# First half of the q and k weights loaded from the ACT queue, and a new order of work on PE, ACT, DVE and POOL

## The chip, the cores and the metric

One Trainium2 chip, eight cores, one program on all of them. Each core computes one batch row (1024 tokens of width 256), and the cores exchange nothing. The time of a run is that of the slowest core, in device microseconds. Every engine of a core (PE for matmuls, ACT, DVE, POOL, and SP, which only issues DMAs) works through its own list of instructions in order and waits on semaphores for the others.

## The reference

For each batch row `x` (1024 x 256), in float32:

```python
qkv = rms_norm(x) @ w_qkv.T;  q, k, v = split(qkv, 3)        # 256 columns each
q, k = rms_norm(q), rms_norm(k)
w = exp(k);  kv = cumsum(w * v);  w = cumsum(w)               # running sums over the 1024 tokens
y = sigmoid(q) * kv / (w + 1e-6)
u, g = split(y @ w_swiglu.T, 2)                               # 256 + 256
x1 = layernorm(x + (x + (u * silu(g)) @ w_out.T))
gate, up = x1 @ (w_gate/127).T, x1 @ (w_up/127).T             # hidden width 768
out = layernorm(x1 + (x1 + (silu(gate) * up) @ (w_down/127).T))
```

## The kernel before

The 1024 tokens are worked on as eight tiles of 128 rows (`n`), in four groups of two tiles (`g` = 0 to 3). A product of float32 values is made of three float16 matmuls: each operand is split into a high part (a cast) and a low part (the rest), and high by high, low by high and high by low are added in PSUM. So most stages come in pairs, `..._hi_part` on ACT or DVE and `..._lo_part` on DVE or POOL.

A group passes through these stages on PE: `stage_qk` (q and k of one tile, six matmuls of 512 columns), `stage_v` (v of both tiles, twelve of 256), `stage_t_w`, `stage_t_kv`, `stage_t_q` (transposes of exp(k), of its product with v and of tanh(q/2), four each), `stage_b_first`, `stage_b_gate`, `stage_b_up` (the products with `w_swiglu`; the first needs `y_h`, the other two also `y_l`), `stage_c` (with `w_out`; its low part needs `p_l`), `stage_x` (transposes of x1), `stage_d_gate` and `stage_d_up` (three steps `k` of 256 hidden rows each for a group), `stage_e_high` and `stage_e_low` (with `w_down`). The running sums are two scans on DVE (`scan_w`, `scan_kv`); DVE then takes a reciprocal of the first for each half of the width (`reciprocal_w`) and forms `numerator`; POOL multiplies them (`y_product`, two halves of a group), ACT casts the result to `y_h` (`y_hi_part`) and POOL forms `y_l` (`y_lo_part`). The factors of the norms of q and k come from POOL too (`x_epsilons`, `rx_power`, `rqk_tiles`), from sums of squares that ACT makes (`x_squares`, `qk_squares`).

The first group is special. Its x comes in as two tiles of 128 KB (`load_first_x`), which PE transposes itself (`first_xT_part`), between matmuls on zeros that fill the wait (`keep_warm`). Then `first_qk(t, c)` multiplies tile `t` with chunk `c` of the q and k weights. Chunk 0 (rows 0 to 127 of the transposed weights, 256 KB, `qk0`) and chunk 1 (`qk1`) have a DMA and a semaphore each; ACT scales and casts a chunk (`qk_hi_part`), DVE forms its low part (`qk_lo_part`).

Nothing is scheduled at run time: the order of the calls at the end of each engine's block is the order in which it works. SP's queue carries, in this order, the two tiles of x, `qk0`, `qk1`, `v`, then transposed x and x of groups 1 to 3, `w_swiglu` and `w_out`; POOL's queue carries the gate, up and down weights, each issued at its place between POOL's computing (`load_gate`, `load_up`, `load_down`). ACT's queue carries one store at the end. PSUM has eight banks; the tables `QK_BANKS` to `LAST_F_BANKS` say which stage writes which, and the bare `pe.wait_ge` lines between stages keep PE from overwriting a bank that is still read.

Of the kernel before, what the change touches and what calls it, by code (L numbers as in the profile page):

```python
# [38 lines left out]
XT_BANKS = (0, 1)  # L39
QK_BANKS = (0, 1, 3, 5, 0, 2, 6, 5)  # L40
V_BANKS = (2, 1, 1, 7)
W_BANKS = (4, 3, 2, 3)
KV_BANKS = (1, 1, 1, 7)
TQ_BANKS = (4, 3, 0, 1)
G_BANKS = (4, 3, 5, 3)
U_BANKS = (7, 6, 0, 7)
O_BANKS = (3, 5, 6, 0)
X1_BANKS = (6, 3, 2, 3)
GATE_BANKS = (2, 5, 4, 5, 5, 0, 2, 2, 0, 1, 0, 7)
UP_BANKS = (0, 2, 6, 0, 1, 1, 0, 1, 2, 7, 2, 2)  # L50
F_BANKS = (2, 3, 3)
LAST_F_BANKS = (2, 7)

F_CLOSED_HIGH, F_CLOSED_LOW = (), (2, 5, 7)


H_LO_POOL = [1, 0, 3, 4, 8, 9, 10, 11]
H_LO_DVE = [2, 5, 7, 6]


def post_ln_layer_kernel(nc, x, x_t, w_qkv_t, w_swiglu_t, w_out_t, w_gate_t, w_up_t, w_down_t, out):
# [7 lines left out]
    with ctx:  # L69
# [154 lines left out]
        def _(sp):  # L224
# [21 lines left out]
            load_qkv("qk0", slice(0, 1), QK)  # L246
# [21 lines left out]
        def _(pe):  # L268
# [284 lines left out]
            pe.wait_ge(ssqk_ready, 8)  # L553
            stage_c(1)
            pe.wait_ge(cumw_done, 6)
            stage_d_gate(0)
            pe.wait_ge(num_ready, 3)
            stage_d_up(0)
            pe.wait_ge(s1_ready, 2)
            stage_d_gate(1)  # L560
            pe.wait_ge(silgate_ready, 1)
            stage_d_up(1)
            stage_d_up(2)
            stage_d_gate(2)
# [15 lines left out]
            stage_d_up(3)  # L580
            pe.wait_ge(num_ready, 4)
            stage_d_up(4)
            pe.wait_ge(silgate_ready, 4)
# [12 lines left out]
            stage_e_high(3)
            pe.wait_ge(h_ready, 5)
            stage_d_up(5)
            pe.wait_ge(s2_ready, 1)
            stage_x(2)  # L600
            stage_e_low(3)
            pe.wait_ge(silgate_ready, 6)
            stage_c(3)
            stage_e_high(4)
            stage_e_high(5)
            pe.wait_ge(x1T_hi, 3)
            pe.wait_ge(x1T_lo, 3)
            stage_d_gate(6)
            pe.wait_ge(s1_ready, 4)
            stage_d_up(6)  # L610
            stage_e_low(4)
            stage_e_low(5)
            pe.wait_ge(silgate_ready, 7)
            stage_d_gate(7)
            pe.wait_ge(h_ready, 6)
            stage_d_up(7)
            pe.wait_ge(s2_ready, 2)
            stage_x(3)
            pe.wait_ge(silgate_ready, 8)
            stage_d_up(8)  # L620
            pe.wait_ge(h_ready, 7)
            stage_d_gate(8)
            pe.wait_ge(h_ready, 8)
            stage_d_gate(9)
            stage_e_high(6)
            pe.wait_ge(p_ready, 4)
            stage_d_up(9)
            pe.wait_ge(silgate_ready, 9)
            stage_d_gate(10)
            stage_e_high(7)  # L630
            pe.wait_ge(h_ready, 9)
            stage_d_up(10)
            stage_e_low(6)
            pe.wait_ge(h_ready, 10)
            stage_d_gate(11)
            pe.wait_ge(h_ready, 11)
            stage_d_up(11)
            stage_e_high(8)
            stage_e_low(8)
            stage_e_low(7)  # L640
            pe.wait_ge(h_ready, 12)
# [690 lines left out]
```

## Time and profile before

| | |
|---|---|
| Median of 2 runs | 88.52 us (88.19 to 88.84) |
| The profiled execution | 88.27 us, span 86.2 us on the slowest core (core 4) |
| Spans of the eight cores | 84.9 to 86.2 us |
| Busy on core 4 | PE 76.5, DVE 64.1, ACT 54.5, POOL 52.5 us |

The span runs from the first to the last instruction of a core; 2.07 us of the profiled execution's time lie outside it. An engine's busy time is the union of its instructions' times. Matmuls overlap, so a start-to-start distance says what one costs the stream: a matmul of 512 columns takes 0.38 us, and the next starts 0.22 us after it. In brackets behind a row of the timeline stands how long the engine had been idle and what ended that.

### The profile page before, as it was taken

The numbers are of one execution on the slowest core, as the hardware profiler recorded it, in microseconds if no ns is written. First come the engines' busy times: TensorE is split into PE (matmuls) and PEld (weight loads), VectorE is DVE, ScalarE is ACT, GpSimd is POOL, SyncE is SP. The second block draws the span as 40 slices with busy tenths as digits, with TensorE's granted clock in tenths as the row PEclk, the third lists the DMA queues.
The fourth block names the chain that finished last, engine by engine and source line by source line (L and its number), as shares of the span: only waits on it lengthen the run. The fifth ranks groups of instructions, "written<-read, shape, count | busy, mean of one in ns | idle before, by whom it ended". The sixth has DMA issues, their size and how long they took to land.

```text
span 86.2 us, 1769 instructions; the slowest of 8 cores (84.9 to 86.2 us)
## 1 busy us (share of the span) xinstructions
PE 76.5 (89%) x612; PEld 60.3 (70%) x612; DVE 64.1 (74%) x118; ACT 54.5 (63%) x130; POOL 52.5 (61%) x87
## 2 busy tenths in 40 slices
PE   4982899999989989997999999999999999999600
PEld 1330375647668868886888988988988988889500
DVE  1013956999996999999999999495974955836850
ACT  5026479999996997881269715809873796752130
POOL 5100679778998896636388717692877230795630
PEclk9999999999999999999999999999999999999999
DMA  1988999490009200000770000000003003000025
GB/s 25 116 213 243 344 310 266 75 168 7 8 0 130 52 0 8 8 0 0 85 98 0 0 8 0 0 0 0 0 8 122 0 0 122 0 8 0 0 72 171
DMA packets 5464, 5.74 MB, mean 67 GB/s; under 512 B 336, under 2 KB 4944, under 8 KB 5456
## 3 DMA queue, kind: packets, MB, share of 16 engines
q1 hardware_dynamic: 3984, 4.33, 18.3%
q0 software_dynamic: 1328, 1.18, 9.9%
q10 hardware_dynamic: 144, 0.13, 0.5%
q8 instruction: 5, 0.08, 0.4%
q14 instruction: 3, 0.02, 0.1%
HBM read 5.77 MB, written 1.05 MB: 79 GB/s over the span
## 4 chain that ended last, share of the span: by engine, by line
PE 49%; POOL 22%; ACT 8%; DMA 6%; issue 6%; DVE 3%; SPq 1%; POOLq 1%; ACTq 0%
PE ps L420 12%; PE ps L417 12%; PE ps L447 9%; DMA qkv_st<-w_qkv_t 6%; POOL rqk L1191 5%; POOL y L1198 4%; PE ps L362 3%; POOL y_l L1202 3%; POOL p_l L1206 3%; PE ps L357 3%; PE ps L356 3%; ACT junk_x L678 2%; PE ps L401 2%; POOL rx L1181 2%; PE ps L334 2%
## 5 line engine op out<-in xcount | busy, mean ns | idle before, releaser
L928 DVE RECIPROCAL rec<-cum_w 128x256 f32<-128x256 f32 x8 | 13.9, 1735 | 0.0
L1210 POOL TENSOR_TENSOR h_l<-h,h_h 128x512 f16<-128x512 f32 x8 | 9.5, 1198 | 5.4 <-ACT h_h L741 5.4
L979 DVE SCALAR_TENSOR_TENSOR h<-ps,h 128x512 f32<-128x512 f32 x12 | 7.9, 670 | 3.7 <-ACT h L737 1.9
L737 ACT ACTIVATE h<-ps 128x512 f32<-128x512 f32 x12 | 7.0, 591 | 5.1 <-PE ps L420 5.0
L1198 POOL TENSOR_TENSOR y<-y,rec 128x256 f32<-128x256 f32 x8 | 6.7, 839 | 4.8 <-DVE y L934 3.1
L741 ACT CAST h_h<-h 128x512 f16<-128x512 f32 x12 | 7.3, 615 | 3.5 <-DVE h L979 3.5
L420 PE MATMUL ps<-x1T_l,up_w 128*128 128x256 f16 x48 | 9.2, 273 | 0.0
L420 PE MATMUL ps<-x1T_l,gate_w 128*128 128x256 f16 x48 | 9.2, 273 | 0.0
L417 PE MATMUL ps<-x1T_h,up_w 128*128 128x256 f16 x48 | 9.2, 273 | 0.0
L417 PE MATMUL ps<-x1T_h,gate_w 128*128 128x256 f16 x48 | 9.2, 273 | 0.0
L357 PE MATMUL ps<-y_h,swi_lo 128*128 128x256 f16 x32 | 7.6, 273 | 0.0
L356 PE MATMUL ps<-y_h,swi_hi 128*128 128x256 f16 x32 | 7.6, 272 | 0.0
L447 PE MATMUL ps<-down_w,h_h 128*128 128x256 f16 x48 | 7.4, 273 | 0.0
L1206 POOL TENSOR_TENSOR p_l<-pr,p_h 128x512 f16<-128x512 f32 x4 | 4.6, 1158 | 4.4 <-ACT p_h L718 4.4
L447 PE MATMUL ps<-down_w,h_l 128*128 128x256 f16 x48 | 7.0, 273 | 0.0
L362 PE MATMUL ps<-y_l,swi_hi 128*128 128x256 f16 x32 | 5.6, 273 | 0.5 <-POOL y_l L1202 0.4
L1202 POOL TENSOR_TENSOR y_l<-y,y_h 128x512 f16<-128x512 f32 x4 | 4.6, 1160 | 1.5 <-ACT y_h L710 1.5
L1172 POOL TENSOR_SCALAR eps_qk<-ssx 128x2 f32<-128x2 f32 x8 | 1.5, 194 | 6.5 <-ACT junk_x L678 6.0
L274 PE MATMUL ps<-zeros 128*128 128x512 f16 x12 | 4.4, 510 | 1.2 <-DVE zeros L852 1.2
L752 ACT ACTIVATE s<-s,nmr,rstd 128x256 f32<-128x256 f32 x6 | 3.3, 592 | 3.2 <-POOL nmr L1234 3.2
L724 ACT ACTIVATE x_in<-x_in,nmr,rstd 128x256 f32<-128x256 f32 x8 | 4.3, 591 | 1.3 <-POOL nmr L1221 1.3
L1191 POOL TENSOR_TENSOR rqk<-argqk,neg_half 128x4 f32<-128x4 f32 (+1 forms) x5 | 4.8, 955 | 0.6
(125 smaller groups left out, 224.2 us busy)
## 6 DMA issues: line engine op xcount, KB each, us to landing
qkv_st<-w_qkv_t SPq DMA_DIRECT2D x3, 256.0 KB, 5.8
xT_in<-x_t SPq DMA_DIRECT2D x3, 256.0 KB, 7.7
x_in<-x SPq DMA_DIRECT2D x3, 256.0 KB, 7.4
out<-s SPq DMA_DIRECT2D x3, 256.0 KB, 2.8
swi_st<-w_swiglu_t SPq DMA_DIRECT2D x1, 512.0 KB, 7.9
gate_w<-w_gate_t POOLq DMA_DIRECT2D x1, 384.0 KB, 5.6
up_w<-w_up_t POOLq DMA_DIRECT2D x1, 384.0 KB, 5.2
down_w<-w_down_t POOLq DMA_DIRECT2D x1, 384.0 KB, 5.9
```

Of the source, the lines that this page charges most:

```text
L356: mm(halves(bank)[:, j, :], swi_hi[:, c, cols], y_h[:, g, c, :], start=(c == 0), stop=False)
L357: mm(halves(bank)[:, j, :], swi_lo[:, c, cols], y_h[:, g, c, :], start=False, stop=False)
L362: last = mm(halves(bank)[:, j, :], swi_hi[:, c, cols], y_l[:, g, c, :], start=False, stop=(c == KC - 1))
L417: mm(dst, w[:, c, cols], x1T_h[:, g, c, :], start=(c == 0), stop=False)
L420: last = mm(dst, w[:, c, cols], x1T_l[:, g, c, :], start=False, stop=(c == KC - 1))
L447: last = mm(f_tile(g, t), part[:, k, i, t * P:(t + 1) * P], down_w[:, 2 * jp + i, :], start=opens, stop=(i == 1 and k in (F_CLOSED_LOW if ...
L741: nc.scalar.copy(h_h[:, k], h[:, k % HB]).then_inc(h_hi, 1)
L928: nc.vector.reciprocal(rec[:, g, c, :], cum_w[:, g, c, :]).then_inc(rec_ready, 1)
L979: nc.vector.scalar_tensor_tensor(h[:, k % HB], halves(UP_BANKS[k]), DEQ, h[:, k % HB], ALU.mult, ALU.mult).then_inc(h_ready, 1)
L1191: nc.gpsimd.tensor_tensor(rqk[:, tiles, :], argqk[:, tiles, :], neg_half_qk[:, 0:n1 - n0, :], ALU.pow).then_inc(rqk_ready, n1 - n0)
L1198: nc.gpsimd.tensor_mul(y[:, g, c], y[:, g, c], rec[:, g, c]).then_inc(y_ready[g], 1)
L1210: nc.gpsimd.tensor_sub(h_l[:, k], h[:, k % HB], h_h[:, k]).then_inc(h_lo_pool, 1)
```

## The change

Four things change, and the computation stays as it was.

1. The load of `qk0` leaves SP's queue, where it stood third, and becomes the first instruction of ACT (`load_first_weights`). All later loads of SP move up by one issue.
2. The calls on PE, ACT, DVE and POOL are put in another order, the stores and SP's other loads excepted.
3. The PSUM banks and the waits that guard them follow the new order. Four waits of PE ahead of `first_qk` go; `first_qk` has the same waits inside, ahead of the matmuls that need them.
4. The second group's F sum is closed by step 4 instead of 5, the third's by 8 instead of 7 (`F_CLOSED_LOW`); the order of steps within `H_LO_POOL` and `H_LO_DVE` follows.

```diff
@@ SP @@
             load_first_x(0)
             load_first_x(1)
-            load_qkv("qk0", slice(0, 1), QK)
             load_qkv("qk1", slice(1, 2), QK)
             load_qkv("v", slice(0, KC), V)
@@ PE @@
             keep_warm(7, 5)
-            pe.wait_ge(first_xT_hi, 1)
-            pe.wait_ge(first_xT_lo, 1)
             first_qk(0, 0)
             first_qk(0, 1)
-            pe.wait_ge(first_xT_hi, 2)
-            pe.wait_ge(first_xT_lo, 2)
...
+            stage_t_w(1)
+            stage_qk(3, 0)
             pe.wait_ge(cumkv_done, 2)
...
             stage_b_first(0)
...
             stage_b_gate(0)
             stage_b_up(0)
+            stage_t_kv(1)
+            pe.wait_ge(cumw_done, 4)
+            stage_qk(3, 1)
+            pe.wait_ge(p_ready, 1)
+            stage_v(2)
             pe.wait_ge(cumkv_done, 4)
-            stage_v(2)
-            pe.wait_ge(p_ready, 1)
+            stage_c(0)
+            pe.wait_ge(silg_ready, 1)
             stage_v(3)
...
+            stage_e_high(8)
+            pe.wait_ge(h_ready, 9)
+            stage_d_up(11)
+            stage_e_low(7)
+            stage_e_low(8)
@@ ACT @@
+            def load_first_weights():
+
+                act.dma_start(qkv_st[:, 0:1, QK], by_chunk(w_qkv_t)[:, 0:1, QK]).then_inc(w_in["qk0"], 16)
+
...
+            load_first_weights()
             nc.scalar.preload_act_table(ACT.Exp)
+            x_squares(0)
             first_xT_hi_part(0)
-            x_squares(0)
             qk_hi_part(0)
+            qk_hi_part(1)
+            first_xT_hi_part(1)
             x_squares(1)
-            first_xT_hi_part(1)
-            qk_hi_part(1)
...
@@ DVE @@
             first_xT_lo_part(0)
             qk_lo_part(0)
+            qk_lo_part(1)
             first_xT_lo_part(1)
-            qk_lo_part(1)
...
             scan_w(0, 0)
-            scan_w(0, 1)
-            reciprocal_w(0, 0)
             scan_kv(0, 0)
             scan_kv(0, 1)
+            scan_w(0, 1)
+            numerator(0)
+            reciprocal_w(0, 0)
             reciprocal_w(0, 1)
-            numerator(0)
...
@@ POOL @@
+            x_epsilons(1)
+            load_gate()
             xT_lo_part(2)
-            load_gate()
-            x_epsilons(1)
+            rqk_tiles(2, 4)
             rx_power(1)
-            rqk_tiles(2, 4)
-            x_epsilons(2)
             xT_lo_part(3)
             y_product(0, 0)
             y_product(0, 1)
-            rx_power(2)
-            load_up()
+            x_epsilons(2)
             y_lo_part(0)
             rqk_tiles(4, 6)
             x_epsilons(3)
+            rx_power(2)
+            load_up()
+            p_lo_part(0)
             rqk_tiles(6, 8)
...
```

How the instructions stand now, at the three places that matter below. First ACT from its first instruction, before:

```order
L756 ACT_TABLE_LOAD
L665 CAST xT_h<-ps 128x2x128
L678 ACTIVATE junk_x,ssx<-x_in 128x256
L653 ACTIVATE qkv_hi<-qkv_st 128x512
L678 ACTIVATE junk_x,ssx<-x_in 128x256
L665 CAST xT_h<-ps 128x2x128
L653 ACTIVATE qkv_hi<-qkv_st 128x512
```

and now (line numbers have moved by up to 8):

```order
L641 DMA qkv_st<-w_qkv_t 128x512
L749 ACT_TABLE_LOAD
L670 ACTIVATE junk_x,ssx<-x_in 128x256
L657 CAST xT_h<-ps 128x2x128
L645 ACTIVATE qkv_hi<-qkv_st 128x512 x2
L657 CAST xT_h<-ps 128x2x128
L670 ACTIVATE junk_x,ssx<-x_in 128x256
```

The DMA of `qk0` (`qkv_st<-w_qkv_t`) is in front of the table load, and the two casts of weights (`qkv_hi`) follow each other; the second used to come after the squares of x and the cast of the second transposed tile.

POOL from the low part of group 2's transposed x (`xT_l`) to that of `p` (`p_l`), before:

```order
L1165 TENSOR_TENSOR xT_l<-xT_in,xT_h 128x2x256
L1152 DMA gate_w<-w_gate_t 128x2x768
...
L1181 TENSOR_TENSOR rx<-argx,neg_half 128x2
L1188 TENSOR_TENSOR argqk<-ssqk,eps_qk 128x4
L1191 TENSOR_TENSOR rqk<-argqk,neg_half 128x4
L1172 TENSOR_SCALAR eps_qk<-ssx 128x2 x2
L1175 TENSOR_SCALAR argx<-ssx 128x2
L1165 TENSOR_TENSOR xT_l<-xT_in,xT_h 128x2x256
L1198 TENSOR_TENSOR y<-y,rec 128x256 x2
L1181 TENSOR_TENSOR rx<-argx,neg_half 128x2
L1152 DMA up_w<-w_up_t 128x2x768
```

and now:

```order
L1165 TENSOR_SCALAR eps_qk<-ssx 128x2 x2
L1168 TENSOR_SCALAR argx<-ssx 128x2
L1145 DMA gate_w<-w_gate_t 128x2x768
L1158 TENSOR_TENSOR xT_l<-xT_in,xT_h 128x2x256
L1181 TENSOR_TENSOR argqk<-ssqk,eps_qk 128x4
L1184 TENSOR_TENSOR rqk<-argqk,neg_half 128x4
L1174 TENSOR_TENSOR rx<-argx,neg_half 128x2
L1158 TENSOR_TENSOR xT_l<-xT_in,xT_h 128x2x256
L1191 TENSOR_TENSOR y<-y,rec 128x256 x2
L1165 TENSOR_SCALAR eps_qk<-ssx 128x2 x2
L1168 TENSOR_SCALAR argx<-ssx 128x2
L1195 TENSOR_TENSOR y_l<-y,y_h 128x512
```

The issue of the gate weights' DMA now stands ahead of `xT_l`, and between the product `y` and its low part `y_l` stand three small operations (`eps_qk`, `argx`) instead of a power (`rx`) and a DMA issue.

PE around the first product with `w_swiglu` (`stage_b_first(0)`, the rows with `swi_hi` and `swi_lo`), before:

```order
L334 MATMUL ps<-ident,wk 128x128 x4
L306 MATMUL ps<-qkv_hi,xT_h 128x512
L307 MATMUL ps<-qkv_lo,xT_h 128x512
...
L310 MATMUL ps<-qkv_hi,xT_l 128x512 x2
L334 MATMUL ps<-ident,kv 128x128 x4
L356 MATMUL ps<-y_h,swi_hi 128x256
L357 MATMUL ps<-y_h,swi_lo 128x256
...
L334 MATMUL ps<-ident,tq 128x128 x4
L362 MATMUL ps<-y_l,swi_hi 128x256 x2
```

and now:

```order
L333 MATMUL ps<-ident,tq 128x128 x4
L333 MATMUL ps<-ident,wk 128x128 x4
L305 MATMUL ps<-qkv_hi,xT_h 128x512
L306 MATMUL ps<-qkv_lo,xT_h 128x512
...
L309 MATMUL ps<-qkv_hi,xT_l 128x512 x2
L355 MATMUL ps<-y_h,swi_hi 128x256
L356 MATMUL ps<-y_h,swi_lo 128x256
...
L361 MATMUL ps<-y_l,swi_hi 128x256 x2
```

Before, the q and k product of the last tile (`stage_qk(3, 1)`, the second set of 512 columns) and the transposes of `kv` stood ahead of it, and the transposes of `tq` filled the wait for `y_l`; now these six matmuls and the `kv` transposes come after the whole stage b, and the rows with `y_l` follow the first part directly.

## Rows read from the trace of the kernel before

**Rows 1.** View of all cores: span and mean granted TensorE clock.
```profile
core 4: 86.2 us, clock 1.000
core 6: 85.8 us, clock 0.999
```

**Rows 2.** Busy time of the engines on core 4, in stretches; clock, DMA share, GB/s.
```profile
24.00:32.00 8.00, 7.23 (x64) 5.96 (x63) 7.22 (x10) 7.29 (x18) 7.38 (x13) 1.00 0.33 49
40.00:78.00 38.00, 38.00 (x351) 34.20 (x349) 29.94 (x56) 23.12 (x43) 22.17 (x31) 1.00 0.13 25
```

**Rows 3.** Timeline of core 4, opening: start, duration, engine, line, operation, idle before.
```profile
0.72 1.28 ACT L756 ACT_TABLE_LOAD   x1 [0.72 <-PEq L1325]
...
3.42 0.69 PE L281 MATMUL ps<-ident,x_in 128*128 128x128 f32 x2
...
7.22 0.63 ACT L653 ACTIVATE qkv_hi<-qkv_st 128x512 f16<-128x512 f32 x1 [2.30 <-DMA qkv_st<-w_qkv_t]
...
8.40 0.63 ACT L653 ACTIVATE qkv_hi<-qkv_st 128x512 f16<-128x512 f32 x1
...
11.34 0.27 PE L326 MATMUL ps<-qkv_hi,xT_h 128*128 128x256 f16 x1
```

**Rows 4.** The cast of chunk 1 on core 6, same view.
```profile
7.70 0.63 ACT L653 ACTIVATE qkv_hi<-qkv_st 128x512 f16<-128x512 f32 x1 [0.49 <-DMA qkv_st<-w_qkv_t]
```

**Rows 5.** SP's issues of the q, k and v weights on core 4, and their time to landing.
```profile
1.65 1.38 SPq L236 DMA_DIRECT2D qkv_st<-w_qkv_t  x3
...
DMA to landing us min/median/max: 5.5/5.8/6.5
```

**Rows 6.** One stretch of core 4 in the opening, columns as in rows 2.
```profile
3.00:4.00 1.00, 1.00 (x5) 0.52 (x4) 0.00 (x0) 0.00 (x0) 0.00 (x0) 1.00 1.18 29
```

**Rows 7.** PE on core 4, where it waits after the opening.
```profile
26.02 0.39 PE L362 MATMUL ps<-y_l,swi_hi 128*128 128x256 f16 x2 [0.40 <-POOL y_l L1202]
...
31.37 0.39 PE L401 MATMUL ps<-wo_hi,p_l 128*128 128x256 f16 x2 [0.37 <-POOL p_l L1206]
...
39.31 0.39 PE L401 MATMUL ps<-wo_hi,p_l 128*128 128x256 f16 x2 [0.49 <-POOL p_l L1206]
```

**Rows 8.** PE on core 4: one stage_qk, its end, stage_b_first(0), the transposes behind.
```profile
20.54 0.38 PE L306 MATMUL ps<-qkv_hi,xT_h 128*128 128x512 f16 x1
...
21.84 0.60 PE L334 MATMUL ps<-ident,wk 128*128 128x128 f32 x4
...
24.16 0.27 PE L356 MATMUL ps<-y_h,swi_hi 128*128 128x256 f16 x1
...
25.03 0.60 PE L334 MATMUL ps<-ident,tq 128*128 128x128 f32 x4
```

**Rows 9.** POOL on core 4, timeline.
```profile
14.49 0.94 POOL L1152 DMA_DIRECT2D gate_w<-w_gate_t  x1
...
18.87 0.44 POOL L1172 TENSOR_SCALAR eps_qk<-ssx 128x2 f32<-128x2 f32 x2
19.40 0.19 POOL L1175 TENSOR_SCALAR argx<-ssx 128x2 f32<-128x2 f32 x1
19.67 1.16 POOL L1165 TENSOR_TENSOR xT_l<-xT_in,xT_h 128x512 f16<-128x512 f32 x1
21.04 2.32 POOL L1198 TENSOR_TENSOR y<-y,rec 128x256 f32<-128x256 f32 x2 [0.22 <-DVE y L934]
...
24.80 1.17 POOL L1202 TENSOR_TENSOR y_l<-y,y_h 128x512 f16<-128x512 f32 x1
```

**Rows 10.** The reciprocal of the second half of group 0, DVE, and the cast y_h, ACT.
```profile
18.69 1.73 DVE L928 RECIPROCAL rec<-cum_w 128x256 f32<-128x256 f32 x1
...
23.39 0.62 ACT L710 CAST y_h<-y 128x512 f16<-128x512 f32 x1 [0.20 <-POOL y L1198]
```

**Rows 11.** The end on core 4: POOL's last h_l, PE's last matmuls.
```profile
78.50 1.16 POOL L1210 TENSOR_TENSOR h_l<-h,h_h 128x512 f16<-128x512 f32 x1 [0.87 <-ACT h_h L741]
...
80.81 0.38 PE L447 MATMUL ps<-down_w,h_l 128*128 128x256 f16 x2
```

More of the change, by code:

```diff
@@ L35 @@
 LAST = NG - 1
[L39 to L58, printed above, removed]
+XT_BANKS = (3, 5)
+QK_BANKS = (1, 2, 4, 1, 6, 7, 0, 2)
+V_BANKS = (6, 3, 5, 4)
+W_BANKS = (7, 2, 1, 2)
+KV_BANKS = (5, 3, 0, 4)
+TQ_BANKS = (2, 1, 7, 3)
+G_BANKS = (4, 3, 5, 6)
+U_BANKS = (5, 5, 6, 4)
+O_BANKS = (3, 6, 7, 0)
+X1_BANKS = (5, 7, 4, 3)
+GATE_BANKS = (1, 5, 6, 2, 6, 1, 5, 1, 5, 5, 1, 5)
+UP_BANKS = (0, 7, 1, 5, 0, 1, 3, 5, 0, 2, 3, 0)
+F_BANKS = (0, 2, 7)
+LAST_F_BANKS = (5, 6)
+F_CLOSED_HIGH, F_CLOSED_LOW = (), (2, 4, 8)
+H_LO_POOL = [0, 1, 3, 4, 8, 9, 10, 11]
+H_LO_DVE = [2, 5, 6, 7]
 def post_ln_layer_kernel(nc, x, x_t, w_qkv_t, w_swiglu_t, w_out_t, w_gate_t, w_up_t, w_down_t, out):
@@ L552, in _ @@
             stage_x(0)
-            pe.wait_ge(ssqk_ready, 8)
+            stage_t_kv(3)
             stage_c(1)
+            pe.wait_ge(cumkv_done, 6)
+            stage_d_up(0)
             pe.wait_ge(cumw_done, 6)
             stage_d_gate(0)
+            stage_d_gate(1)
+            pe.wait_ge(s1_ready, 2)
+            stage_d_gate(2)
             pe.wait_ge(num_ready, 3)
-            stage_d_up(0)
-            pe.wait_ge(s1_ready, 2)
-            stage_d_gate(1)
+            stage_d_up(1)
@@ L561, in _ @@
             pe.wait_ge(silgate_ready, 1)
-            stage_d_up(1)
             stage_d_up(2)
-            stage_d_gate(2)
-            pe.wait_ge(silgate_ready, 2)
+            pe.wait_ge(silgate_ready, 3)
+            stage_b_first(2)
             pe.wait_ge(h_ready, 1)
-            stage_b_first(2)
+            stage_e_high(0)
             pe.wait_ge(h_ready, 2)
-            stage_e_high(0)
+            stage_x(1)
             stage_b_gate(2)
             stage_e_high(1)
-            pe.wait_ge(cumw_done, 8)
@@ L573, in _ @@
-            stage_x(1)
             stage_b_up(2)
             stage_e_low(0)
+            pe.wait_ge(silg_ready, 3)
+            stage_d_up(3)
             stage_e_low(1)
-            pe.wait_ge(silg_ready, 3)
+            pe.wait_ge(cumw_done, 8)
             stage_d_gate(3)
             pe.wait_ge(p_ready, 3)
[L580 to L583, printed above, removed]
             stage_d_gate(4)
-            pe.wait_ge(h_ready, 3)
@@ L597, in _ @@
[L597 to L641, printed above, removed]
-            pe.wait_ge(silgate_ready, 12)
+            stage_e_high(3)
+            pe.wait_ge(s2_ready, 1)
+            stage_d_up(4)
@@ new lines, in _ @@
+            pe.wait_ge(p_ready, 4)
+            stage_x(2)
+            pe.wait_ge(silgate_ready, 6)
+            stage_d_up(5)
+            stage_e_low(3)
+            pe.wait_ge(h_ready, 5)
+            stage_c(3)
+            stage_e_high(5)
+            stage_e_high(4)
+            stage_e_low(5)
+            stage_e_low(4)
+            stage_d_gate(6)
+            pe.wait_ge(num_ready, 4)
+            stage_d_up(6)
+            pe.wait_ge(h_ready, 6)
+            stage_d_gate(7)
+            pe.wait_ge(silgate_ready, 7)
@@ new lines, in _ @@
+            stage_d_up(7)
+            pe.wait_ge(h_ready, 7)
+            stage_x(3)
+            pe.wait_ge(s1_ready, 3)
+            stage_e_high(6)
+            pe.wait_ge(s1_ready, 4)
+            stage_d_up(8)
+            pe.wait_ge(h_ready, 8)
+            stage_d_gate(8)
+            pe.wait_ge(s2_ready, 2)
+            stage_d_up(9)
+            stage_e_low(6)
+            pe.wait_ge(silgate_ready, 9)
+            stage_d_gate(9)
+            stage_e_high(7)
+            stage_d_up(10)
@@ L794, in _ @@
             p_hi_part(0)
+            qk_squares(6)
+            qk_squares(7)
             nc.scalar.preload_act_table(ACT.Exp)
```

167 lines of the change are left out of this document (79 added, 88 removed).

## Prediction

> **What bounds the kernel now.** I read the view of all cores first: core 4 sets the time with 86.2 us, core 6 follows with 85.8, both at full clock [rows 1], so no difference between them is one of clock. Outside the span lie 88.27 - 86.2 = 2.07 us. Then the busy time by stretches: from 40 us to 78 us PE has no idle time at all, while in 24 to 32 us PE and POOL are both busy for nine tenths [rows 2]. So PE's list of matmuls is the bound from 40 us on, and an earlier end needs either an earlier start of that list or fewer waits in it. Third, the timeline of the opening shows where the list begins in earnest. ACT sits idle for 2.30 us until the first weights land and casts chunk 0 at 7.22 and chunk 1 at 8.40; PE gets through its twelve first q and k matmuls only by 11.34, when stage_v begins [rows 3]. From the second cast to there it is 2.94 us, and core 6, which cast chunk 1 at 7.70 after a wait of 0.49 us for the DMA itself [rows 4], ends 0.4 us ahead of core 4: the delay of chunk 1 goes through to the end. Last, PE's waits behind the opening, all three for a low part that POOL makes: 0.40, 0.37 and 0.49 us [rows 7]. These are modelled; in the stream of starts they are more. Eight matmuls took 25.03 - 24.16 = 0.87 us, so one of this size costs the stream 0.11; the four transposes of tq from 25.03 should have made room at 25.47, and the start at 26.02 came 0.55 us late [rows 7, 8]. With the four such places between 24 and 40 us the stream lost about 2.2 us.
>
> **The opening.** The DMA of chunk 0 is issued at about 0.72 instead of 1.65, where ACT now starts its table load [rows 3, 5]: 0.93 us earlier. Chunk 1 moves up by one issue of SP, 1.38 / 3 = 0.46 us, to 1.65 [rows 5]. The issue costs ACT the same half microsecond, and so puts the table load off to end at about 2.5 us; it is covered, since ACT has nothing to do until the transposes that start at 3.42 [rows 3]. Chunk 0 is no longer what counts, since ACT now casts the chunks back to back; what counts is the landing of chunk 1. Before, that was issued at 2.1 and landed a middle 5.8 us later, at 7.9, on core 4, yet was cast only at 8.40, since x's squares and the second transposed tile stood ahead of it [rows 3, 5]. If the landing does not move, core 4 gains 8.40 - 7.9 = 0.5 us and core 6, which waited for that landing, gains nothing; the slowest span is then 85.8, **0.4 us** less. If it moves with its issue, core 4 gains 0.96 and core 6 0.46: 85.3, **0.9 us** less. Which one? From 3 to 4 us core 4 moved 29 GB/s, though its DMA engines were occupied throughout [rows 6]: an earlier issue may use that hole or may just wait longer. I take 0.6 us, between the two. What comes behind keeps its length: with the second low part of the weights ahead of the second transposed tile on DVE, PE needs again about 2.9 us from the cast to stage_v. The values v are issued 0.46 us earlier too and landed up to 6.5 us after their issue [rows 5], at 9.1; their two DVE operations must be through by 10.8, and have 0.5 us of slack.
>
> The DMA page of the Trainium skill ("DMA: Bandwidth & Descriptors", section "Issuing engines are not separate DMA queues") says that DMAs of different issuing engines interleave on the same 16 engines, so that a second issuer saves only sequencer time. By that rule the opening gives at most the issue distances above, and the sum would be the same; its other consequence is a rival below.
>
> **The middle, 14 to 40 us.** I count in core 4's old clock with the opening unmoved. On POOL, what precedes y_product(0, 0) loses one x_epsilons (0.44 + 0.19 us and gaps, 0.7) [rows 9], but starts with x_epsilons(1), which must await ACT's fourth square of x at 14.7, then issues the gate weights (0.94) and only then makes xT_l of group 2 (1.16), done at 17.5; PE reaches the matmuls that need it at 17.7, with 0.2 us to spare. With two powers of q, k and x and the last xT_l POOL is ready for y at 20.75, against 21.04. DVE has both scans and the numerator ahead of the two reciprocals of 1.73 us, and the second ends at 21.0 instead of 20.4 [rows 10]. A half of y_product costs from 0.75 us (what it costs later on) to 1.16 us (2.32 for the pair) [rows 9]; nearest is the pair at the same place, of which the second half starts clear of the reciprocals, so y is complete at 22.6 (22.4 to 23.4), 0.75 us earlier than at 23.36. ACT's cast takes 0.62 [rows 10]: y_h at 23.2.
>
> PE meanwhile has one stage_qk (1.30) and one set of transposes less ahead of stage_b_first(0), and reaches it at 22.9 instead of 24.16 [rows 8]. It waits **0.33 us**. Its eight matmuls (25.03 - 24.16 = 0.87) end at 24.07; y_l needs 22.6 + 0.7 + 1.17 = 24.4 [rows 9], another wait of **0.35 us**. The stage now ends at 26.2, some 1.6 us earlier, and the qk stage and transposes follow it, so PE is then where it was. The gain is behind that: silu, p and p_l of group 0 come over a microsecond earlier, p_l no longer stands behind the last powers, and stage_c(0) finds it, which takes the wait at 31.37 away (0.5 in the stream). In the same way I get for the second group 0.2 (y_h), 0.4 (y_l) and 0.2 us (p_l) where the stream lost 0.3 and 0.65. With 0.2 us at the first transposes the sum of losses is 1.7 against 2.2: a gain of **0.5 us**. Bounds: all of it, 2.2; or a loss, below.
>
> **40 us to the end.** PE's matmuls are the same ones. At the places where an order changed, I find the low parts of x1, y, p and h ready by at least 0.1 us, so I cost it at nothing; the cover is thinnest at stage_x(1) (0.1) and stage_b_first(3) (0.1). At the very end stage_e_high(8) moves ahead of stage_d_up(11): 0.44 us less between that and the last low part. POOL made it from 78.50 to 79.66 for matmuls that start four pairs of 0.22 us ahead of the last one, at 79.93 [rows 11], a slack of 0.3; that leaves a wait of 0.15 to 0.2 us. The tail behind PE (81.2 to 86.2, the last sums, powers and store) is unchanged. Loss **0.2 us**.
>
> Sum: -0.6 - 0.5 + 0.2 = -0.9 us; span 85.3, and 85.3 + 2.07 = 87.4 us. The profiled execution (88.27) stands 0.25 us below the median of the two runs.
>
> **Rivals.**
> A. *Forecast*, 86.8 to 87.9 us: chance 0.48.
> B. *Chunk 1 lands more than its issue earlier, and waits vanish.* The hole of 29 GB/s fills with chunk 0 [rows 6], chunk 1 is cast a microsecond earlier, and y is done at 22.4. Opening -1.3, middle -0.9, end +0.2: 88.27 - 2.0 = 86.3 us. Against it: v and group 1's x must follow as well. 85.9 to 86.75: chance 0.20.
> C. *Sharing.* The tiles of x, which alone held the DMA engines until 3 us, share them with 256 KB of weights, and land later; the first tile's transposes start at up to 4.9 instead of 3.42 [rows 3]. Three casts and squares of ACT then stand ahead of the weights (1.2 us) and chunk 1 is cast no earlier than before on the quick cores; the opening gives 0, or 0.2 on core 4. With the middle's 0.5 and the end's 0.2: 88.0 us. The same page's section "Queues, rings and completion order" has each DMA engine take turns between its queues a packet at a time, which is this mechanism. What speaks against: the first transposes have some 2 us of slack before the weights. 87.9 to 88.4: chance 0.17.
> D. *POOL becomes the bound from 15 to 25 us, slower than before.* Nothing but 0.2 us lies between xT_l of group 2 and PE, behind a DMA issue; if the pair of y takes 2.32 us and begins at 21.0, y_h is ready at 24.0 and b_first waits 1.1 us instead of 0.33, with no stage_qk behind which to hide. If xT_l slips by 0.5 as well, the powers and the sums slip too: 0.8 + 0.5, and with the same again for group 1 (0.5) 1.8 us over the forecast: 89.2 us. It decides when y_h(0) comes later than 24.2 in core 4's old clock. 88.4 and up: chance 0.15, of which 0.04 lies above 90.3.
>
> The likeliest is A, so the predicted time is 87.4. The range leaves out the lower edge of B and the upper part of D: 86.1 to 88.9. Against the median of 88.5, 2% is 1.8 us (about what a measurement of this kernel can tell from no change): under 86.75 lies B with 0.20, over 90.3 the end of D with 0.04, between them 0.76.
>
> **What would show it.** The cast of chunk 1 starts without squares ahead of it and at 7.2 to 7.9 on the slower cores. PE's waits are for y_h and y_l (under 0.5 each) and none for p_l of group 0. PE is full from 40 us, with a wait of about 0.2 ahead of its last low part, and the span minus PE's end stays at 5 us. It is wrong if PE waits over 0.8 us at b_first(0), if the first transposes come after 4.5 us and the weights are not early, or if new waits show between 40 and 78 us.

## The result and the profile after

The changed kernel takes 90.76 us in the median of eleven runs, against 88.25 us of ten runs of the kernel before on the same chip. The ratio is 1.027 with a 95% interval of 1.023 to 1.031: slower by 2.4 us. (The highest of the eleven, 100.23 us, was taken with a lower granted clock, 0.83, on two cores; such runs are left out of every ratio here.) Each ratio below is against the kernel before on the same chip, where its median was 88.10 to 88.15 us. The forecast was 87.4 us with a range up to 88.9, so both the sign and the range were wrong. The profiled run has 90.61 us, of which 2.0 lie outside the span, as before.

View of all cores, kernel after, which answers to [rows 1]:

```profile
core 0: 88.4 us, clock 0.985
...
core 2: 88.6 us, clock 0.999
...
core 4: 86.9 us, clock 0.996
```

I cut each span at the start of stage_v and at the start of PE's last pair of matmuls. On core 4 before these are 11.34 and 80.81 us [rows 3, 11], on core 2 after 11.85 and 82.99 us. Opening, middle and tail were 11.34, 69.47 and 5.4 us and are 11.85, 71.14 and 5.6 us: of the 2.4 us the opening brings 0.5, the middle 1.7, the tail 0.2. (The tail differs by more than that from core to core: 5.3 to 5.8 us before, 5.1 to 5.9 after.) On all eight cores the middle was 69.45 to 70.22 and is 70.87 to 71.73 us.

**The opening.** Timeline of core 2, kernel after, PE and then ACT: start, duration, engine, line, operation, count, idle before.

```profile
4.71 0.69 PE L280 MATMUL ps<-ident,x_in 128*128 128x128 f32 x2 [1.22 <-DMA x_in<-x]
...
6.47 2.34 PE L273 MATMUL ps<-zeros 128*128 128x512 f16 x5
8.61 0.63 PE L288 MATMUL ps<-qkv_hi,xT_h 128*128 128x512 f16 x1
9.03 0.63 PE L290 MATMUL ps<-qkv_hi,xT_l 128*128 128x512 f16 x1
9.46 0.61 PE L292 MATMUL ps<-qkv_lo,xT_h 128*128 128x512 f16 x1
9.88 0.40 PE L288 MATMUL ps<-qkv_hi,xT_h 128*128 128x512 f16 x1
...
11.85 0.27 PE L325 MATMUL ps<-qkv_hi,xT_h 128*128 128x256 f16 x1
...
82.99 0.38 PE L446 MATMUL ps<-down_w,h_l 128*128 128x256 f16 x2
```

```profile
5.70 1.38 ACT L645 ACTIVATE qkv_hi<-qkv_st 128x512 f16<-128x512 f32 x2
```

Both chunks of weights are there early: ACT casts them together from 5.70 us, while the kernel before cast the second at 8.40 on its slowest core [rows 3]. But x is late. The first transposes start at 4.71 instead of 3.42 us, after PE had stood idle for 1.22 us for the DMA of x. The five matmuls on zeros behind the second pair then start 0.43 us apart, twice the 0.22 of the full clock, so at the lower of its two levels, 1.2 GHz; before they took 1.24 to 2.11 us on the eight cores, here 2.34. They hold the real matmuls back to 8.61, and the first three of these are slow too. On core 0 it is the same (4.70, stage_v at 12.16); on cores 4 to 7 the transposes start at 3.9 to 4.1 and stage_v at 10.01 to 10.74 us.

**The middle.** PE on core 4, kernel after: its three waits for group 0, two of which answer to the first two of [rows 7], and one at b_first(3) that was not there before.

```profile
23.15 0.27 PE L355 MATMUL ps<-y_h,swi_hi 128*128 128x256 f16 x1 [0.89 <-ACT y_h L702]
...
24.45 0.39 PE L361 MATMUL ps<-y_l,swi_hi 128*128 128x256 f16 x2 [0.27 <-POOL y_l L1195]
...
29.89 0.27 PE L396 MATMUL ps<-wo_hi,p_h 128*128 128x256 f16 x1 [0.47 <-issue]
...
55.62 0.27 PE L355 MATMUL ps<-y_h,swi_hi 128*128 128x256 f16 x1 [0.19 <-ACT y_h L702]
```

In the stream of starts, counted as in the prediction, these cost 1.06, 0.43, 0.64 and 0.34 us. With 0.34 and 0.28 for y of group 1, 0.23 for its p_l and 0.20 for the last low part it is 3.5 us on core 4; before it was 2.2. On cores 1, 3, 5 and 7 another 0.6 us is lost ahead of the first transposes of exp(k), as on core 3 (before, 0.77 us on core 5, 0.37 on core 6 and under 0.3 on the others):

```profile
13.92 0.66 PE L333 MATMUL ps<-ident,wk 128*128 128x128 f32 x4 [0.45 <-ACT wk L697]
```

What holds y_h back stands on the two engines that make it. Core 4 after, POOL's timeline:

```profile
19.97 2.39 POOL L1191 TENSOR_TENSOR y<-y,rec 128x256 f32<-128x256 f32 x2
...
28.07 1.17 POOL L1199 TENSOR_TENSOR p_l<-pr,p_h 128x512 f16<-128x512 f32 x1
...
31.01 0.72 POOL L1191 TENSOR_TENSOR y<-y,rec 128x256 f32<-128x256 f32 x1
...
53.74 1.09 POOL L1191 TENSOR_TENSOR y<-y,rec 128x256 f32<-128x256 f32 x1 [0.42 <-DVE rec L921]
```

and DVE's:

```profile
20.24 1.52 DVE L871 SCALAR_TENSOR_TENSOR swi_lo<-swi_st,swi_hi 128x1024 f16<-128x1024 f32 x1
...
28.31 1.48 DVE L876 SCALAR_TENSOR_TENSOR wo_lo<-wo_st,wo_hi 128x512 f16<-128x512 f32 x1
...
30.32 1.74 DVE L921 RECIPROCAL rec<-cum_w 128x256 f32<-128x256 f32 x1
...
53.55 0.69 DVE L977 TENSOR_TENSOR h_l<-h,h_h 128x512 f16<-128x512 f32 x1
```

Read them side by side. A half of y beside a reciprocal takes 0.72 us (31.01), so the first half ends at about 20.7. swi_lo, opened at 20.24, ends at 21.76, 1.1 us after that; the second half of y ends at 22.36, 0.6 us after swi_lo. Later p_l ends at 29.24, and wo_lo, opened at 28.31, ends 0.55 us behind it at 29.79; stage_c(0) starts 0.1 us later. In these rows the engines take turns: what began first goes through, and the other stands still with its row already open. The kernel before had it too, on core 4. Two rows of its DVE timeline:

```profile
20.88 1.21 DVE L878 SCALAR_TENSOR_TENSOR swi_lo<-swi_st,swi_hi 128x1024 f16<-128x1024 f32 x1
...
28.59 0.68 DVE L883 SCALAR_TENSOR_TENSOR wo_lo<-wo_st,wo_hi 128x512 f16<-128x512 f32 x1
```

and two of POOL's:

```profile
28.52 1.01 POOL L1191 TENSOR_TENSOR rqk<-argqk,neg_half 128x4 f32<-128x4 f32 x1
...
30.17 1.15 POOL L1206 TENSOR_TENSOR p_l<-pr,p_h 128x512 f16<-128x512 f32 x1
```

swi_lo came first there, and the pair of y that opened at 21.04 for 2.32 us [rows 9] was 0.9 us of standing still and 1.4 us of work. The Trainium skill ("SBUF — State Buffer", section "SBUF: two separate sides") says that an operation of GpSimd and one of DVE with two SBUF inputs exclude each other at a shared pair of ports: whichever starts first gets the pair "for the whole instruction; the other fully blocks". The rows of y, swi_lo, p_l and wo_lo agree, down to the sums above. One pair does not: POOL's power (`rqk`) was open from 28.52 to 29.53, and wo_lo, begun at 28.59, took its 0.68 us all the same. So beside a power the measured rule is weaker than that sentence.

### The profile page after: what moved, and what is told of

The parts are those of the page before. It is cut to its first block, busy times and chain, and to the rows that moved or that the text cites. A ratio compares the mean times of both kernels' runs of the same rounds, so it can differ in the third digit from the quotient of the medians.

```text
span 88.6 us, 1764 instructions; the slowest of 8 cores (86.9 to 88.6 us)
## 1 busy us (share of the span) xinstructions
PE 78.7 (89%) x612; PEld 60.7 (68%) x612; DVE 66.2 (75%) x118; ACT 54.7 (62%) x130; POOL 52.6 (59%) x87
## 4 chain that ended last, share of the span: by engine, by line
PE 42%; DVE 22%; POOL 12%; issue 8%; ACT 6%; DMA 4%; POOLq 1%; DVEq 0%; ACTq 0%
PE ps L446 8%; DVE rec L921 7%; PE ps L419 7%; PE ps L416 7%; DMA x_in<-x 4%; POOL y L1191 4%; PE ps L273 3%; PE ps L361 3%; DVE cum_kv L916 3%; POOL xT_l L1158 3%; DVE y L927 2%; PE ps L355 2%; POOL y_l L1195 2%; PE ps L333 2%; PE ps L356 2%
## 5 line engine op out<-in xcount | busy, mean ns | idle before, releaser
L273 PE MATMUL ps<-zeros 128*128 128x512 f16 x12 | 5.7, 631 | 1.2 <-DVE zeros L845 1.2
L898 DVE SCALAR_TENSOR_TENSOR kv<-ps,rx,wk 128x256 f32<-128x256 f32 x8 | 3.5, 450 | 3.9 <-ACT wk L697 3.9
L678 ACT ACTIVATE junk_qk<-ps 128x256 bf16<-128x256 f32 x8 | 3.1, 385 | 3.5 <-PE ps L292 3.5
L446 PEld LDWEIGHTS ps<-down_w,h_l 128*128 128x128 f16 x48 | 4.6, 98 | 0.8 <-POOL h_l L1203 0.3
```

Source lines behind the costliest of these rows:

```text
L273: mm(ps[:, bank, :], zeros[:, 0:P], zeros[:, :], start=True, stop=True)
L446: last = mm(f_tile(g, t), part[:, k, i, t * P:(t + 1) * P], down_w[:, 2 * jp + i, :], start=opens, stop=(i == 1 and k in (F_CLOSED_LOW if ...
```

## The experiments

What was left: is it the load or the order, and which piece of the order.

**The load alone**, in the kernel before.

```diff
-            load_qkv("qk0", slice(0, 1), QK)          # SP
+            load_first_weights()                      # ACT, first instruction
```

> The kernel before with the load of chunk 0 as ACT's first instruction, in the old order. Theory S (two causes): the load alone makes the slowest opening worse, since the tiles of x land at about 4.7 us instead of 3.3 on some cores and PE's matmuls on zeros behind them then run at half clock; stage_v starts at about 12.0 instead of 11.34 on the slowest core: 88.9 us, 0.6 over the kernel before. Rival O (the order is all of it): the load is harmless, 88.2 us or up to 0.5 less, as on the cores of die 1.

Measured: ratio 1.0075 (1.004 to 1.011), 0.7 us slower. The middle is unchanged (69.48 to 69.81 us); the first transposes start at 3.58 to 5.18 us; stage_v starts at 9.49 on core 1, earlier than on any core before, and at 11.96 on core 0. Timeline of PE there:

```profile
4.93 0.69 PE L280 MATMUL ps<-ident,x_in 128*128 128x128 f32 x2 [1.43 <-DMA x_in<-x]
...
6.69 2.34 PE L273 MATMUL ps<-zeros 128*128 128x512 f16 x5
8.82 0.63 PE L288 MATMUL ps<-qkv_hi,xT_h 128*128 128x512 f16 x1
```

So the load alone costs time: it brings some cores ahead, but the time is that of the slowest one, and on four of the eight the transposes start 1.2 to 1.7 us later than on the same core before.

**The order alone**: the changed kernel with the load back in third place on SP.

```diff
+            load_qkv("qk0", slice(0, 1), QK)          # SP
-            load_first_weights()                      # ACT
```

> The changed kernel with chunk 0 back as third load of SP. Theory S: x lands at 3.3 us as before, chunk 1 is cast at about 7.9, so stage_v starts at 10.9 on the slowest core, 0.5 us earlier than in the kernel before; the new order loses 1.7 us between there and PE's end: 89.4 us. Rival O: 90.7 us, nothing comes back. Rival L (the load is all of it): 88.0 us.

Measured: ratio 1.025 (1.020 to 1.030). The first transposes are back at 3.29 to 3.45 and stage_v at 9.77 to 10.75 us, but the middle is 71.7 us on all eight cores: where weights come late, the 0.6 us at the first transposes of exp(k) shows everywhere. So the order costs about 2.2 us and the load 0.7; together they give 2.4 and not 2.9. The rows suggest why: with the load on ACT, four cores cast chunk 1 early and are spared that 0.6. But the intervals of the three ratios are wide enough for the plain sum, so this is not shown.

**A smaller load beside x**: in the kernel before, the second tile of x (128 KB) goes through ACT's queue, and the weights stay.

```diff
-            load_first_x(1)                           # SP
+            load_first_x_tile(1)                      # ACT, first instruction
```

> The kernel before with the second tile of x, instead of weights, issued by ACT as its first instruction; chunk 0 follows the first tile on SP at 1.2 us. Theory T (what stands beside the first tile of x on the DMA engines delays it): with 128 KB instead of 256 beside it the first transposes start at 3.3 to 4.0 us and never at 4.7 as with the weights; chunk 1 is cast up to 0.4 us earlier; 87.9 us against 88.1. Rival Q (any load on a second queue delays the first tile by more than a microsecond): transposes at 4.5 us or later on some cores, matmuls on zeros at half clock behind them, 88.8 us as with the weights.

Measured: ratio 0.999 (0.996 to 1.003). The first transposes start at 3.29 to 3.82 and stage_v at 10.42 us at the latest. With half the bytes beside it the first tile loses at most 0.5 us, and nothing is gained in the end.

**The zeros**: the changed kernel without the last five matmuls on zeros.

```diff
-            keep_warm(7, 5)
```

> The changed kernel without the last five matmuls on zeros ahead of first_qk. Theory Z (on the cores where x is late these five, 2.2 us at half clock, hold back the real ones, whose weights have been ready since 7.0 us): first_qk starts at 6.5 to 7.2 us there, its twelve matmuls run at half clock in part, and stage_v starts at about 11.0 on those cores instead of 12.0; 90.3 us against 90.76. Rival K (the zeros are needed for the clock): all twelve matmuls and stage_v run at half clock, stage_v starts at 12 us or later and the spans grow.

Measured: 90.06 us, ratio 1.022 (1.018 to 1.027), where the changed kernel had 1.027 (1.023 to 1.031): 0.4 to 0.7 us less, with intervals that overlap, so the trace has to tell. Core 7 had its x still later than core 2 above, and yet:

```profile
5.20 0.69 PE L280 MATMUL ps<-ident,x_in 128*128 128x128 f32 x2 [1.70 <-DMA x_in<-x]
...
6.97 0.62 PE L288 MATMUL ps<-qkv_hi,xT_h 128*128 128x512 f16 x1
7.38 0.63 PE L290 MATMUL ps<-qkv_hi,xT_l 128*128 128x512 f16 x1
```

The real matmuls start at 6.97 instead of 8.61, at the same low clock, and stage_v at 10.27. On the five cores whose transposes start at 4.59 or later, stage_v starts at 10.07 to 11.04, in the changed kernel at 11.85 and 12.16; over all runs with the zeros such a core has 10.78 to 12.28. So a good part of what a late x costs goes through the zeros: they fill a wait for weights that is no longer there.

**wo_lo** ahead of p_product(0) in the changed kernel, clear of POOL's p_l.

```diff
+            wo_lo_part()
             p_product(0)
             scan_kv(1, 0)
             scan_kv(1, 1)
-            wo_lo_part()
```

> The changed kernel with wo_lo_part moved on DVE from behind scan_kv(1, 1) to ahead of p_product(0), where DVE stood idle for 0.9 us. Theory P (DVE's operations on SBUF alone are drawn out while POOL works): the operation takes 0.69 us instead of 1.48, the wait of 0.6 us ahead of stage_c(0) goes, 90.2 us against 90.76 for the changed kernel. Rival: it takes 1.4 us wherever it stands, p_product(0) comes 0.5 us later, and the sum is 90.7 us.

DVE on core 0, then PE at stage_c(0):

```profile
25.98 0.62 DVE L876 SCALAR_TENSOR_TENSOR wo_lo<-wo_st,wo_hi 128x512 f16<-128x512 f32 x1
```

```profile
29.72 0.27 PE L327 MATMUL ps<-qkv_hi,xT_l 128*128 128x256 f16 x1
29.83 0.27 PE L396 MATMUL ps<-wo_hi,p_h 128*128 128x256 f16 x1
```

0.62 us instead of 1.48, no loss at stage_c(0) instead of 0.64, and 0.17 instead of 0.34 at b_first(1): on the cores that lose nothing at the first transposes the middle is 70.01 to 70.39 us where it was 70.87 to 71.18. A single run, 90.02 us, can be compared; that is no ratio, the gain is read from the trace.

**swi_lo** also moved, behind scan_w(1, 0), so that swi_lo is not beside y_product(0).

```diff
-            swi_lo_part()
             kv_tile(2)
             scan_w(1, 0)
+            swi_lo_part()
```

> As e5_wo_lo_early, with swi_lo_part moved on DVE behind kv_tile(2) and scan_w(1, 0), which read PSUM, so that y_product(0, 1) on POOL no longer starts beside it. Theory P: that half of y takes 0.75 us instead of 1.7, y_h is cast 0.9 us earlier, and PE waits for swi_lo instead: the loss at stage_b_first(0) falls from 1.06 to about 0.5 us, 89.7 us. Rival (the half of y is slow by itself, or any DVE work beside it slows it): the half takes 1.2 us or more, the loss stays at 1 us or grows since swi_lo is later, 90.3 us or more.

POOL on core 0, then PE:

```profile
20.07 1.41 POOL L1191 TENSOR_TENSOR y<-y,rec 128x256 f32<-128x256 f32 x2
21.57 1.50 POOL L1165 TENSOR_SCALAR eps_qk<-ssx 128x2 f32<-128x2 f32 x2
```

```profile
23.12 0.27 PE L355 MATMUL ps<-y_h,swi_hi 128*128 128x256 f16 x1 [0.77 <-DVE swi_lo L871]
...
24.64 0.28 PE L361 MATMUL ps<-y_l,swi_hi 128*128 128x256 f16 x1 [0.48 <-POOL y_l L1195]
```

The pair takes 1.41 instead of 2.39 us, as the theory said. The total missed it: PE now waits for swi_lo itself, and two operations on two columns, 0.45 us before, stood behind swi_lo for 1.50 us, so that y_l was late. The losses are 0.93 and 0.64 instead of 1.06 and 0.43, the middle 70.41 to 70.45 us on the cores with an early chunk 1, so nothing is gained on top of the moved wo_lo. The single run that can be compared has 90.28 us.

**The squares of the second tile** back between the two casts, in the changed kernel.

```diff
             qk_hi_part(0)
+            x_squares(1)
             qk_hi_part(1)
             first_xT_hi_part(1)
-            x_squares(1)
```

> The changed kernel with x_squares(1) on ACT between the two casts of weights instead of behind the second transposed tile. Theory R (the powers on POOL wait for these squares, and exp(k) for the powers): on the cores where chunk 1 lands late, PE's loss ahead of the transposes of w falls from 0.6 to under 0.1 us and the stretch from stage_v to PE's end from 71.7 to 71.1 us; on the others chunk 1 is cast up to 0.4 us later. 90.6 us. Rival (the 0.6 us belongs to the powers alone): no change of that loss.

Measured: ratio 1.025 (1.021 to 1.029), 90.24 us, by the total no clear step from 1.027. The loss ahead of exp(k)'s transposes is 0 to 0.28 us instead of 0.6, and the middle 70.84 to 71.41 us on all cores. Core 1, the only one here whose chunk 1 is cast as late as on those four, loses 0.28. So the squares, which feed POOL's factors and through them exp(k), are about half of that wait; the forecast of under 0.1 us was missed.

**An earlier cast in the kernel before**: chunk 1 ahead of the second transposed tile, on ACT and its low part on DVE.

```diff
-            first_xT_hi_part(1)                       # ACT
             qk_hi_part(1)
+            first_xT_hi_part(1)
...
-            first_xT_lo_part(1)                       # DVE
             qk_lo_part(1)
+            first_xT_lo_part(1)
```

> The kernel before with nothing changed but the cast of chunk 1 on ACT ahead of the cast of the second transposed tile, and its low part on DVE ahead of that tile's. By the reasoning of the prediction the cast starts 0.35 us earlier on the cores where it does not wait for the landing, and stage_v with it: 87.8 us against 88.1. Rival (the landing of chunk 1 or of v sets it): 88.1 us, no change.

Measured: ratio 1.000 (0.997 to 1.003). stage_v starts at 11.06 us at the latest, and on six cores 0.19 to 0.9 us are lost at the transposes of exp(k), where it was 0.05 on core 4, the slowest, before (and 0.15 to 0.77 on four others). PE's last pair of matmuls starts at 80.88 us at the latest, before at 80.81: what the opening gains is handed back there.

**Three faults taken back together** in the changed kernel: load on SP, squares between the casts, wo_lo early (the three diffs above).

> The changed kernel with three of its faults taken back together: the first weights load from SP's queue as before (third), the squares of the second tile stand between the two casts of weights again, and wo_lo is made ahead of p_product(0). Theory (the parts add up): the opening is the old one or better, stage_v starts on the slowest core at 10.4 to 10.8 us (11.3 in the kernel before); from there to the last matmul 70.1 to 70.6 us, since the 0.6 ahead of the first transposes of exp(k) and the 0.64 at stage_c(0) go, while 1.06 at stage_b_first(0), 0.43 behind it and 0.34 at stage_b_first(3) stay; 88.2 to 88.9 us in all, within 1% of the kernel before. Rival (something else in the order is slow as well): from stage_v to the last matmul still over 71 us, 89.5 us.

Measured: 88.87 us, ratio 1.008 (1.005 to 1.010); stage_v at 10.46 us at the latest, the middle 70.27 to 70.75 us. The three together explain 1.9% of the 2.7%, or 1.7 of the 2.4 us; time and middle lie at the upper edge of what was expected. The largest losses left, 1.06 and 0.43 at y of group 0 and 0.35 at b_first(3), are the ones not touched. The 0.6 at the first transposes went only in part: six cores still lose 0.33 to 0.45 there, where the order alone lost 0.56 to 0.62.

**The same with swi_lo in two pieces**, so that each has a short turn.

```diff
-            swi_lo_part()
             kv_tile(2)
             scan_w(1, 0)
+            swi_lo_part(0)
             kv_tile(3)
             scan_w(1, 1)
+            swi_lo_part(1)
```

> The run with the three faults taken back, and DVE makes swi_lo in two pieces, one of them behind scan_w(1, 0) and the other behind scan_w(1, 1); each piece has the columns that one half of the stage needs, and stage_b_gate(0) waits for the second. Theory: the pair y_product(0) takes about 1.4 us instead of 2.4, y_h comes 0.8 to 0.9 us earlier, and stage_b_first(0) waits 0.2 to 0.5 us instead of 1.06 with 0.4 to 0.6 at stage_b_gate(0); from stage_v to the last matmul 69.6 to 70.0 us, 87.6 to 88.2 us in all. Rival (the two pieces hold up POOL's small operations behind y, so that y_l is late): the sum of the two waits stays at 1.5 us, and the time is that of the run without the split.

Core 0, POOL, then DVE, then PE:

```profile
19.57 1.41 POOL L1198 TENSOR_TENSOR y<-y,rec 128x256 f32<-128x256 f32 x2
...
22.39 1.16 POOL L1202 TENSOR_TENSOR y_l<-y,y_h 128x512 f16<-128x512 f32 x1
```

```profile
22.95 1.14 DVE L877 SCALAR_TENSOR_TENSOR swi_lo<-swi_st,swi_hi 128x512 f16<-128x512 f32 x1
```

```profile
24.15 0.39 PE L362 MATMUL ps<-y_l,swi_hi 128*128 128x256 f16 x2 [1.03 <-DVE swi_lo L877]
```

y is quick and b_first(0) loses 0.40, but the second piece now stands behind y_l until 23.5 and the gate stage loses 1.19. The sum is 1.6 us, and the time 89.06 us, ratio 1.011 (1.007 to 1.015): the rival's case, though the last to come was DVE's piece, where it had said POOL's y_l.

**The same idea in the kernel before**: swi_lo in two pieces behind kv_tile(3) and scan_w(1, 0), and on POOL:

```diff
-            load_up()
             y_lo_part(0)
+            load_up()
...
-            rx_power(3)
             p_lo_part(0)
+            rx_power(3)
```

> The kernel before with the same idea: swi_lo in two pieces, behind kv_tile(3) and behind scan_w(1, 0), so that neither stands beside y_product(0); on POOL y_lo_part(0) ahead of load_up and p_lo_part(0) ahead of rx_power(3). Theory (the two engines take turns at the memory, so the order decides): y_product(0) takes 1.4 to 1.5 us instead of 2.32, y_l of group 0 is made 0.5 to 1 us earlier, the loss of 0.55 us at it goes, that at p_l of group 0 (0.53) falls to 0.2 to 0.5; 0.5 to 0.8 us faster, ratio 0.991 to 0.995. Rival (the wait only moves): y_l comes earlier and p_l does not, and the sum of both losses stays at 1.1 us; ratio 0.998 to 1.002.

Core 0, POOL, then PE:

```profile
20.32 1.42 POOL L1205 TENSOR_TENSOR y<-y,rec 128x256 f32<-128x256 f32 x2 [0.20 <-DVE y L940]
21.70 1.15 POOL L1188 TENSOR_TENSOR rx<-argx,neg_half 128x2 f32<-128x2 f32 x1
23.08 1.47 POOL L1209 TENSOR_TENSOR y_l<-y,y_h 128x512 f16<-128x512 f32 x1 [0.23 <-ACT y_h L712]
...
27.60 0.71 POOL L1195 TENSOR_TENSOR argqk<-ssqk,eps_qk 128x4 f32<-128x4 f32 x1
...
29.43 1.15 POOL L1213 TENSOR_TENSOR p_l<-pr,p_h 128x512 f16<-128x512 f32 x1
```

```profile
30.64 0.39 PE L403 MATMUL ps<-wo_hi,p_l 128*128 128x256 f16 x2 [0.94 <-POOL p_l L1213]
...
33.43 0.27 PE L356 MATMUL ps<-y_h,swi_hi 128*128 128x256 f16 x1 [0.43 <-ACT y_h L712]
```

The pair takes 1.42 instead of 2.32 us, and under 0.12 us is lost at y_h and y_l of group 0, where it was 0.15 and 0.55. But p_l loses 1.10 instead of 0.53, and y of group 1, which now has a power between p_l and itself, 0.59 where nothing was lost before. Ratio 1.005 (1.003 to 1.008), 0.5 us slower; theory and rival both had it lower.

From stage_v to the start of p_l it is 18.8 us in both kernels (30.17 - 11.34 [rows 3] on core 4 before, 29.43 - 10.61 here), though a power less stands ahead of p_l here (0.69 us) and y no longer stands still (0.9). The rows show where that 1.6 us went: the power behind y, beside the first piece of swi_lo, takes 1.15 us instead of 0.69; y_l, beside the second, 1.47 instead of 1.17; argqk, beside wo_lo (27.58 to 28.25), 0.71 instead of 0.20; and POOL waits 0.23 for y_h. That is 1.5 us. So the standing still was moved, not removed, and POOL is busy from y to p_l in both kernels: a gain inside its list moved PE's wait to the next place that POOL feeds.

## Why the prediction was wrong

**The bound.** That PE's list is the bound from 40 us on was right but for the 0.34 us at b_first(3). For 14 to 40 us the prediction priced PE's waits one by one, as if the operations of POOL and DVE kept their lengths wherever they stand. In the changed kernel and in the last experiment they did not. Nor is POOL alone nine tenths busy in 24 to 32 us: DVE (7.22 of 8 us) and ACT (7.29) are too [rows 2].

**The opening, forecast -0.6, measured +0.5 us.** The step on the weights held: on core 4 chunk 1 was cast at 6.64 instead of 8.40, on its landing:

```profile
6.64 0.63 ACT L645 ACTIVATE qkv_hi<-qkv_st 128x512 f16<-128x512 f32 x1 [0.89 <-DMA qkv_st<-w_qkv_t]
```

The stretch from 3 to 4 us, 29 GB/s before [rows 6], moved 363 there; that is rival B's hole being filled. But core 4 is one of eight: over all of them the median of chunk 1's landing went from 7.3 to 6.8 us, about its issue's 0.46, and the latest only from 7.93 to 7.75. The step that failed is "what comes behind keeps its length", 2.9 us from the cast to stage_v. It was 2.9 us on the four cores whose chunk 1 is cast at 7.08 us or later, but 4.10 on core 4 and 5.40 on core 2, which cast it at 6.64 and 6.45: there the first real matmuls started only at 7.84 and 8.61, behind x and the zeros. With it failed the argument against rival C, that the transposes have two microseconds of slack. They start at 3.46 to 4.71 us, in the load-only run at up to 5.18. This is rival C's mechanism, and its bound of 4.9 was about right; its price, 0 to 0.2 us, was not, since it left out the zeros. They take up to 2.34 us and start behind the late transposes; without them the real matmuls on such a core start 1.6 us earlier (6.97 against 8.61).

**The middle, forecast -0.5 with +0.2 for the end, measured +1.7 us together.** Three terms were mis-sized.

- Half of y: 0.75 us was assumed up to 1.16, and the row behind it, 2.32 us for the pair, was put down to the reciprocals. Both are wrong: a half takes 0.72 us beside a reciprocal, and 1.71 us with its wait when swi_lo begins between the halves. POOL began y even earlier than forecast, 9.2 us behind stage_v against 9.4 to 9.7, but y_h was ready 0.4 us later. PE was there 0.2 us earlier: the prediction gave it one set of transposes less ahead of b_first(0), but both orders have five sets there, and the stage_qk alone (1.30) gives 24.16 - 0.15 - 1.30 = 22.7 instead of 22.9. With 0.1 us from the cast's end to the matmul that makes 1.06 us out of 0.33. The size is the 1.1 us of rival D, but not by D's path: D needed y to begin at 21.0 and y_h to come later than 24.2 in core 4's old clock; y began at 20.6 and y_h was there at 23.6. The pair alone was as slow as D had it, for a turn lost in the middle. In the changed kernel no experiment gave PE this time back: the two waits for y of group 0 sum to 1.5 to 1.6 us in all of them.
- stage_c(0): forecast no loss, measured 0.64. p_l was there, as forecast (made by 29.24); wo_lo, which the prediction did not look at, was not. Moved clear of p_l, it cost nothing.
- The first transposes: 0.2 forecast, 0.6 measured on four cores. The prediction moved x_squares(1) behind both casts and followed only the casts, not POOL's factors and exp(k) behind the squares. With the squares moved back about half of the 0.6 stays, and its cause is open.

The second group was forecast at 0.8 us of losses and has 0.85.

**40 us to the end.** The last low part lost 0.20 us as forecast. The cover of 0.1 us at b_first(3), named as thin, did not hold: y of group 3 took 1.09 instead of 0.73 us beside the low part of h that the new order puts there, about the 0.34 that PE lost. That is read from the rows alone; no run tests it. The tail kept its length within 0.2 us on the slowest core.

**Rivals and range.** C's mechanism and D's size came true in one run: added they give 88.0 + (89.2 - 87.4) = 89.8 us, still 0.8 short of the profiled 90.61. The prediction treated as alternatives what can happen together, and so its range ended at 88.9.

What stays open: about 0.2 us of the middle that no loss over 0.12 us explains (0.03 on core 4); the 0.8% that is left when the three faults are taken back, most of it at y of group 0; and why x lands late on some cores and not on others, of which the runs show only that it differs from execution to execution.

## What to carry to other kernels

When a step is moved beside another engine's step, look for which two operations of DVE and POOL now overlap and exclude each other, not only for when their inputs are ready: here the same two operations cost 1.4, 2.3 or 2.4 us by who starts first. An earlier transfer is paid for by the one that flies with it, so price what the delayed one feeds, fillers included. Where an engine is nine tenths busy, add up its whole list between two points that PE needs, standing still included, before hoping for a gain inside it.

## What was not expected of the hardware

- DVE's low parts (two inputs in memory) and POOL's products, low parts and small operations stand still for each other, and the profile shows it as a longer duration, not as idle time: swi_lo 1.20 us when it comes first and 1.52 to 1.68 when y does, wo_lo 0.62 and 1.48, and even POOL's two operations on two columns 0.45 and 1.50 us. POOL's powers are an exception in one direction: wo_lo took 0.62 to 0.68 us while one of 1.01 was open, but a power that opened beside swi_lo took 1.15 instead of 0.69. A half of y beside a reciprocal took its usual 0.72 us.
- With a DMA of 256 KB on a second queue, issued together with x's 128 KB, x's transposes start at 3.58 to 5.18 us instead of 3.29 to 3.5; with 128 KB there at 3.29 to 3.82.
- Matmuls at half rate under a granted clock of 1.00. On core 2 of the changed kernel eight matmuls of 512 columns follow one another at the 1.2 GHz level (0.43 us apart), behind 1.22 us in which PE was idle; the rate, not the clock shown for the stretch, tells it:

```profile
6.50:8.60 2.10, 2.10 (x6) 0.73 (x5) 2.02 (x5) 1.25 (x4) 0.55 (x2) 1.00 0.88 273
```

This is the view of busy time in one stretch of core 2, with columns as in [rows 6]: PE counts as fully busy and moves half as much.
